# Cross attention with two heads per 128 rows: whole fp32 keys and queries, scores on 64-row tiles of both heads in turn

### Which function is being tuned?

```python
q = (lat @ Wq).reshape(b, n, 16, 64).transpose(0, 2, 1, 3)        # b 4, n 512
k, v = jnp.split(ctx @ Wkv, 2, axis=-1)                            # 1024 context rows
k = apply_rope(k.reshape(b, s, 16, 64).transpose(0, 2, 1, 3), cos, sin)
v = v.reshape(b, s, 16, 64).transpose(0, 2, 1, 3)
attn = jnp.clip(jnp.einsum('bhnd,bhsd->bhns', q, k) * 64 ** -0.5, -11.0, 11.0)
out = jnp.einsum('bhns,bhsd->bhnd', jax.nn.softmax(attn, axis=-1), v)
```

### What was edited?

Keys and queries stay whole in fp32. Two heads share the 128 rows of a turned key tile, so a piece is turned in one group of four transposes; the splits, the copy of the queries by DMA and the sum `acc_s` are gone. Scores are fp32 matmuls over 64 rows, one for each head and key tile. Cross attention runs over 32 steps of two key tiles; each of a step's two PSUM banks holds one head's scores of both tiles. GpSimd adds up the first head's probabilities and VectorE the second's, and the matmuls with ones take both sums. The pieces left to be made in cross attention, the queries, reciprocals and normalisation stand at other places.

```diff
-    key = m.sb("key", [P, HALF, XD])
-    key_hl = m.sb("key_hl", [P, 2, HALF, 2, XD])
+    key = m.sb("key", [P, 2, HALF, XD])
...
-    UNITS = plan((12, NO, NO, NO, NO, 0, 3), (13, NO, NO, NO, NO, 5, 7), (14, 13, 14, NO, NO, 20, 21), (15, 23, 23, NO, NO, 28, 30))
+    UNITS = plan((12, NO, NO, NO, NO, 0), (13, NO, NO, NO, NO, 2), (14, 5, 6, NO, NO, 9), (15, 10, 11, NO, NO, 14))
...
-            for a in range(2):
-                mine, other = slice(a * XD, (a + 1) * XD), slice((1 - a) * XD, (2 - a) * XD)
-                sp.dma_start(q2[other, p % 2, a].bitcast(F32), q2[mine, p % 2, a].bitcast(F32)).then_inc(q_dup[p % 2], 16)
...
-            pool.tensor_tensor(key_hl[:, i % 2, :, 1, :], key[:], key_hl[:, i % 2, :, 0, :], ALU.subtract).then_inc(klo_done, 1)
...
+        def turn_keys(i):
...
+            for c in range(HPAIRS):
+                mm = pe.transpose(ps[:, turned_bank(i), c * P:(c + 1) * P], key[:, i % 2, 2 * c:2 * c + 2].rearrange("p a d -> p (a d)"), ident[:])
...
-            for a in range(2):
-                h = 2 * (p % (XP // 2)) + a
-                for part_q in range(2):
-                    mm = pe.matmul(ps[:, u % S_RING, a * NQ:(a + 1) * NQ], k_t[:, h, kt * P:(kt + 1) * P], q2[:, p % 2, a, part_q, :],
-                                   start=(part_q == 0), stop=(part_q == 1))
+            for kk in range(2):
+                keys_at = slice((2 * j + kk) * P, (2 * j + kk + 1) * P)
+                for a in range(2):
+                    mine = slice(a * XD, (a + 1) * XD)
+                    mm = pe.matmul(ps[:, (2 * d + a) % S_RING, kk * NQ:(kk + 1) * NQ], k_t[mine, pair, keys_at], q2[mine, p % 2, :],
+                                   start=True, stop=True)
...
-            for a in range(2):
-                mm = pe.matmul(ps[a * XD:(a + 1) * XD, QD_BANK, NQ:2 * NQ], ones[:], src[:, a * NQ:(a + 1) * NQ], start=first, stop=last)
+            for kk in range(2):
+                for a in range(2):
+                    mm = pe.matmul(ps[a * XD:(a + 1) * XD, QD_BANK, NQ:2 * NQ], ones[:], sources[a][:, kk * NQ:(kk + 1) * NQ],
+                                   start=(first and kk == 0), stop=(last and kk == 1))
...
-            for a in range(2):
-                mine = slice(a * XD, (a + 1) * XD)
-                act.copy(q2[mine, p % 2, a, 0, :], ps[mine, QD_BANK, 0:NQ]).then_inc(q2hi_done, 1)
+            act.copy(q2[:, p % 2, :], ps[:, QD_BANK, 0:NQ]).then_inc(q2_done, 1)
...
-            dve.tensor_tensor(key_hl[:, i % 2, :, 0, :].bitcast(F32R), rot_a[:].rearrange("p h a d -> p h (a d)"),
-                              rot_b[:].rearrange("p h a d -> p h (a d)"), ALU.add).then_inc(khi_done, 1)
...
+        for b in range(2 * ND):
+            d, a = divmod(b, 2)
+            p, j = divmod(d, JS)
+            dve.wait_ge(exp2_done, b + 1)
+            dve.tensor_scalar(probs_2[:, b % PROBS], probs_2[:, b % PROBS], CLIP_HI, CLIP_LO, ALU.min, ALU.max).then_inc(clip_done, 1)
+            if a and j and d < ND - 1:
+                dve.wait_ge(clip_done, b + 1)
+                if j == 1:
+                    dve.wait_ge(den2_mm, p)
+                    dve.tensor_tensor(acc_d[:], probs_2[:, (b - 2) % PROBS], probs_2[:, b % PROBS], ALU.add).then_inc(accd_done, 1)
+                else:
+                    dve.wait_ge(accd_done, p * ADDS + j - 1)
+                    dve.tensor_tensor(acc_d[:], acc_d[:], probs_2[:, b % PROBS], ALU.add).then_inc(accd_done, 1)
+            if a == 0 and j == 3 and p:
+                invert(p - 1, 0)
+            if a and j == 3 and p:
+                invert(p - 1, 1)
                 normalise_cross(p - 1)
```

More of the change, by code:

```diff
@@ L67 @@
 CLIP_HI, CLIP_LO = float(np.exp(CLIP)), float(np.exp(-CLIP))
-S_RING, PROBS = 3, 6
-ADDS = CT // 2 - 1
+JS = CT // 2
+ND = XP * JS
+HPAIRS = XP // 2
+S_RING, PROBS = 3, 8
+ADDS = JS - 1
 NE, TOPK, HID = 8, 2, 352
@@ L235, in decoder_layer @@
          "attn_wo": ([P, QUADS, D], F32)},
-        {"k_t1": ([P, HALF, CS], F32R), "val_1": ([P, CT, HW], F32), "w_q": ([P, KC, INNER], F32), "q2": ([P, 2, 2, 2, NQ], F32R),
+        {"k_t1": ([P, HPAIRS, CS], F32), "beside_1": ([P, HPAIRS, CS], F32), "val_1": ([P, CT, HW], F32), "w_q": ([P, KC, INNER], F32), "q2": ([P, 2, NQ], F32),
          "probs_2": ([P, PROBS, 2 * NQ], F32), "acc_d": ([P, 2 * NQ], F32), "acc_p": ([P, 2 * NQ], F32),
-         "acc_s": ([P, 2 * NQ], F32), "rec": ([P, NQ], F32), "o_norm_2": ([P, XP, NQ], F32), "lat_t": ([P, KC, NQ], F32)},
+         "rec": ([P, NQ], F32), "o_norm_2": ([P, XP, NQ], F32), "lat_t": ([P, KC, NQ], F32)},
     )
     (kst, qst, r_sb, v, rel_x, bias, sc, probs_1, probs_t, o_1, w_o, k_t1, val_1, w_q, q2,
-     probs_2, acc_d, acc_p, acc_s, rec, o_norm_2, lat_t) = (places[n] for n in (
+     probs_2, acc_d, acc_p, rec, o_norm_2, lat_t) = (places[n] for n in (
          "kst", "qst", "r_sb", "v", "rel_x", "bias", "sc", "probs_1", "probs_t", "o_1",
-         "attn_wo", "k_t1", "val_1", "w_q", "q2", "probs_2", "acc_d", "acc_p", "acc_s", "rec", "o_norm_2", "lat_t"))
+         "attn_wo", "k_t1", "val_1", "w_q", "q2", "probs_2", "acc_d", "acc_p", "rec", "o_norm_2", "lat_t"))
     early = w_o[:].rearrange("p g d -> p (g d)")
@@ L270, in decoder_layer @@
         "c_st croot_done cvar_done clog_done crs_done c_norm c_mm ct_done chi_done clo_done")
[L272 to L279, removed]
+    whi_done, wlok_done, wlov_done, kk_mm, vv_mm, rot_done, key_done, kt_done, vv_done, kt_mm = m.sems(
+        "whi_done wlok_done wlov_done kk_mm vv_mm rot_done key_done kt_done vv_done kt_mm")
+    lat_mm, latt_done, x1b_done, q2_mm, q2_done, s2_mm, exp2_done, clip_done, pv2_mm = m.sems(
+        "lat_mm latt_done x1b_done q2_mm q2_done s2_mm exp2_done clip_done pv2_mm")
+    accd_done, accp_done, den2_mm, rec_done, on_done, y2_mm, res2_done = m.sems(
+        "accd_done accp_done den2_mm rec_done on_done y2_mm res2_done")
     xt_mm, xt_done, gate_mm, gexp_done, weight_done, wt_mm, wt_done, wb_mm, rt_done = m.sems(
@@ L358, in kv, with turned_bank, acc_count @@
         return half, t, (k_t0, k_t1)[half], (val_0, val_1)[half]
-    def acc_count(u):
-        p, kt = divmod(u, CT)
-        return p * ADDS + max(kt // 2, 1)
+    def turned_bank(i):
+        return V_BANK if i in LATE else KT_BANK
+    def acc_count(v):
+        p, j = divmod(v // 2, JS)
+        return p * ADDS + max(j, 1)
     def low_context(eng, i):
@@ L457, in _ @@
         sp.dma_start(w_q[:], io["xWq"].rearrange("(c p) n -> p c n", p=P)).then_inc(wq2_in, 16)
-        for p in range(XP):
-            sp.wait_ge(q2lo_done, 2 * p + 2)
-            for a in range(2):
-                mine, other = slice(a * XD, (a + 1) * XD), slice((1 - a) * XD, (2 - a) * XD)
-                sp.dma_start(q2[other, p % 2, a].bitcast(F32), q2[mine, p % 2, a].bitcast(F32)).then_inc(q_dup[p % 2], 16)
[L465 to L477, removed]
+        sp.wait_ge(kk_mm, PIECES)
+        sp.dma_start(xw_o[:], io["xWo"].rearrange("(c p) n -> p c n", p=P)).then_inc(wo2_in, 16)
+        sp.wait_ge(pv2_mm, ND // 2)
+        sp.dma_start(gate[:], io["gateT"].rearrange("(c p) e -> p c e", p=P)).then_inc(gate_in, 16)
+        sp.dma_start(e_bias[:], io["ebias"].rearrange("(a n) -> a n", a=1).broadcast_to([P, NE])).then_inc(gate_in, 16)
+        sp.dma_start(s_up[:], io["supT"].rearrange("(c p) n -> p c n", p=P)).then_inc(shared_in, 16)
+        hid0 = 0
+        for j, n in enumerate(HCH):
+            sp.dma_start(s_down[0:n, j, :], io["sdownT"][hid0:hid0 + n]).then_inc(shared_in, 16)
+            hid0 += n
         for t in range(QT):
@@ L521, in keys @@
             pool.wait_ge(rot_done, i + 1)
-            pool.wait_ge(klo_done, i)
-            pool.tensor_tensor(key[:], rot_a[:].rearrange("p h a d -> p h (a d)"),
+            if i >= 2:
+                pool.wait_ge(kt_mm, i - 1)
+            pool.tensor_tensor(key[:, i % 2], rot_a[:].rearrange("p h a d -> p h (a d)"),
                                rot_b[:].rearrange("p h a d -> p h (a d)"), ALU.add).then_inc(key_done, 1)
-            pool.wait_ge(key_done, i + 1)
-            pool.wait_ge(khi_done, i + 1)
-            pool.tensor_tensor(key_hl[:, i % 2, :, 1, :], key[:], key_hl[:, i % 2, :, 0, :], ALU.subtract).then_inc(klo_done, 1)
         keys(0)
@@ L569, in _ @@
             hid0 += n
[L570 to L576, removed]
-                else:
-                    pool.wait_ge(accp_done, p * ADDS + kt // 2 - 1)
-                    pool.tensor_tensor(acc_p[:], acc_p[:], probs_2[:, u % PROBS], ALU.add).then_inc(accp_done, 1)
-            for what, i in UNITS.get(u - 1, ()):
+        for d in range(ND):
+            p, j = divmod(d, JS)
+            b = 2 * d
+            if j and d < ND - 1:
+                pool.wait_ge(clip_done, b + 1)
+                if j == 1:
+                    pool.wait_ge(den2_mm, p)
+                    pool.tensor_tensor(acc_p[:], probs_2[:, (b - 2) % PROBS], probs_2[:, b % PROBS], ALU.add).then_inc(accp_done, 1)
+                else:
```

(199 more changed lines are left out.)

70 lines of the change are left out of this document (12 added, 58 removed).

### What does the profiler show before the change?

The page is one execution under the profiler, slowest core; times in us unless marked ns, Lnnn a source line. Parts: engine busy times, 40 slices in busy tenths (PEclk is TensorE's granted clock), DMA queues, the critical chain, the costliest instruction groups (busy, mean ns, idle before and its releaser), DMA issues.

```text
span 284.6 us, 5027 instructions; the slowest of 8 cores (272.6 to 284.6 us)
## 1 busy us (share of the span) xinstructions
PE 254.0 (89%) x1652; PEld 181.7 (64%) x1652; DVE 195.7 (69%) x410; ACT 141.2 (50%) x302; POOL 114.4 (40%) x112
## 2 busy tenths in 40 slices
PE   5919698989998999999999999999896999998981
PEld 5517586767876887877766656665554766675860
DVE  2264585868878785376897898989383376757555
ACT  1253458868797855345655344445151333213481
POOL 5413665334816042325952352737060232600360
PEclk9978799999999999999999999999796899999996
DMA  6989967589986703001011010174859130000001
GB/s 153 229 165 188 200 177 240 136 287 272 271 262 213 208 2 150 0 2 36 1 40 36 3 38 0 39 101 71 217 69 220 24 71 0 2 0 0 2 1 37
DMA packets 22328, 29.63 MB, mean 104 GB/s; under 512 B 4000, under 2 KB 16000, under 8 KB 22304
## 3 DMA queue, kind: packets, MB, share of 16 engines
q1 hardware_dynamic: 20688, 26.17, 34.4%
q0 software_dynamic: 1616, 3.15, 7.4%
HBM read 20.40 MB, written 8.13 MB: 100 GB/s over the span
## 4 chain that ended last, share of the span: by engine, by line
PE 54%; DMA 18%; DVE 12%; issue 5%; ACT 5%; POOL 3%; SPq 2%; DVEq 0%; ACTq 0%; POOLq 0%
PE ps L663 9%; PE ps L884 9%; PE ps L903 8%; DMA q<-q 5%; PE ps L701 4%; PE ps L739 4%; DMA scratch_r<-r_sb 3%; DMA ctx_in<-in_ctx 3%; DMA scratch_q<-q_hl 3%; PE ps L844 3%; DMA qst<-scratch_q 2%; PE ps L929 2%; PE ps L753 2%; PE ps L986 2%; DMA bias<-scratch_r 2%
## 5 line engine op out<-in xcount | busy, mean ns | idle before, releaser
L1221 ACT ACTIVATE probs<-ps 128x512 f32<-128x512 f32 x64 | 38.3, 598 | 61.3 <-PE ps L884 61.1
L884 PE MATMUL ps<-q,k_t 128*128 128x256 f32 x256 | 49.2, 316 | 4.0 <-DMA q<-q 4.0
L884 PEld LDWEIGHTS ps<-q,k_t 128*128 128x128 f32 x256 | 36.7, 195 | 22.1 <-issue 16.2
L523 POOL TENSOR_TENSOR key<-rot_a,rot_b 128x512 f32<-128x512 f32 x16 | 25.1, 1570 | 63.3 <-DVE rot_b L1337 63.3
L1490 DVE TENSOR_SCALAR probs<-probs 128x512 f32<-128x512 f32 x64 | 34.0, 535 | 23.3 <-ACT probs L1221 22.9
L903 PE MATMUL ps<-probs,val 128*64 128x256 f32 x256 | 43.0, 417 | 0.5 <-DVE probs L1490 0.4
L663 PE MATMUL ps<-w_hi,c_hi 128*128 128x512 f32 x64 | 28.6, 446 | 0.5 <-DVE c_lo L368 0.5
L579 POOL TENSOR_TENSOR acc_p<-acc_p,probs 128x512 f32<-128x512 f32 x16 | 20.5, 1282 | 20.3 <-DVE probs L1490 20.3
L1368 DVE CUSTOM_DVE_ANT_0 sc<-ps,bias 128x512 f32<-128x512 f32 x32 | 21.7, 681 | 6.9 <-PE ps L727 4.1
L663 PE MATMUL ps<-w_lo,c_hi 128*128 128x512 f32 x64 | 25.7, 401 | 0.0
L663 PE MATMUL ps<-w_hi,c_lo 128*128 128x512 f32 x64 | 25.6, 401 | 0.0
(11 more groups left out here) (177 smaller groups left out, 466.3 us busy)
## 6 DMA issues: line engine op xcount, KB each, us to landing
scratch_r<-r_sb SPq DMA_DIRECT2D x8, 512.0 KB, 5.2
scratch_r<-r_sb SPq DMA_DIRECT2D x8, 384.0 KB, 3.5
bias<-scratch_r SPq DMA_DIRECT2D x8, 384.0 KB, 4.0
stage<-in_xWkv SPq DMA_DIRECT2D x4, 512.0 KB, 8.3
bias<-scratch_r SPq DMA_DIRECT2D x8, 256.0 KB, 5.4
q<-q SPq DMA_DIRECT2D x16, 128.0 KB, 2.3
kst<-k_hl SPq DMA_DIRECT2D x12, 128.0 KB, 5.9
moe_up<-in_upT POOLq DMA_DIRECT2D x4, 352.0 KB, 6.8
```

The source lines that it names most:

```text
L523: pool.tensor_tensor(key[:], rot_a[:].rearrange("p h a d -> p h (a d)"), rot_b[:].rearrange("p h a d -> p h (a d)"), ALU.add).then_inc(key ...
L884: mm = pe.matmul(ps[:, u % S_RING, a * NQ:(a + 1) * NQ], k_t[:, h, kt * P:(kt + 1) * P], q2[:, p % 2, a, part_q, :], start=(part_q == 0), ...
L1221: act.activation(probs_2[:, u % PROBS], ps[:, u % S_RING, :], ACT.Exp, scale=XD ** -0.5).then_inc(exp2_done, 1)
```

### How fast was the old version?

| what | before |
|---|---|
| median of 3 runs | 284.22 us (284.13 to 285.49) |
| profiled execution, span of the slowest core (core 1) | 284.6 us |
| spans of the other cores | 272.6 to 281.3 us |
| TensorE busy | 254.0 us (89%) |
| VectorE busy | 195.7 us (69%) |
| ScalarE busy | 141.2 us (50%) |
| GpSimd busy | 114.4 us (40%) |
| mean granted TensorE clock, core 1 | 0.956 |

### What was expected?

TensorE was taken to set the pace in cross attention. Savings of 8 (waits and clock) + 4 (scores) + 4 + 3 (transposes), minus 4.7 (denominators) and 5 (late queries), gave 9 to 10 us saved: 274.5 us, between 266 and 283.

### What happened to the run time?

The edit cost 6.5% of the run time.

The changed kernel took 302.03 us (median of 4, 300.57 to 304.61) against 284.37 us before (median of 4): a ratio of 1.0646, 95% interval 1.057 to 1.0722. The profiled execution has a span of 299.3 us on core 1 against 284.6 us. Ratios and medians leave out executions in a slower state of the chip; beside the last two experiments only two of the kernel before are left (283.7 and 285.96 us), so for these no ratio is given and medians are compared.

The account below looks back on a forecast made before the run.

Parts of the forecast that it names:

- about 1 us in each of five pairs, 5 us: Cross attention: next pair's queries wait on TensorE for reciprocals moved to the last key pair; 5 us lost.
- about 4 us as won back: Cross attention: granted clock at 0.83 and 0.77 over 20 us recovers without the query copy; roughly 4 us saved.
- the waits for the copied queries: Cross attention: TensorE's two idle waits for late copied queries go with the copy; 4.0 us saved.
- 1.16 us in place of 2 x 0.67: Cross-attention scores: 64-row tiles side by side make a key-tile pair cheaper; 6 us over 32 pairs, taken as 4 us.
- The rival named as strongest: Cross-attention scores: 64-row tiles take turns, 2.12 us per key-tile pair, +25 us, about 303 us; chance one in ten.
- The transposes that were dropped: Sixteen groups of 0.59 us go: seven from 117 us on save 4 us, nine in self attention 3 us.
- The denominators: Denominator matmuls on two separate sums, twice as many: 7 x 0.58 + 0.6 = 4.7 us lost.
- The end: After the last score matmul: 0.6 us lost, the addend in the denominators' 7 x 0.58 + 0.6 = 4.7 us.

Follow-up runs that it names:

- the last two experiments: Changed kernel with GpSimd's additions cut to 8 columns: 275.4 us; kernel with earlier reciprocals and doubled sum buffers, scoring one head's tiles first: 271.6 us.
- the kernel without the waits: Changed kernel with reciprocals in the third step and two sets of sum buffers: 270.86 us, ratio 0.9498 to the kernel before.

### Why was the prediction wrong?

The prediction was 274.5 us; measured were 302.03 us, 6.5% slower than before. The main cause is that TensorE waits for VectorE's reciprocals before it can make the next queries, 18.7 us in five waits, and that its clock falls behind them. With only the sum buffers doubled and the reciprocals placed one step earlier the kernel took 270.9 us, 0.950 of the time before: 0.115 of that time, 33 us, hung on this one dependence.

- **The step that failed: "about 1 us in each of five pairs, 5 us" for the late reciprocals.** The place and the number of the waits were right, five of them ahead of the queries; the size was 3.7 us each. The estimate counted two clips and an addition ahead of the reciprocals, and put nothing for a VectorE that is held before them or slowed meanwhile. It was both: from the denominators to the second reciprocal it needed 7.8 us, where TensorE had about 5 us of other work. First, there is one sum buffer on each of two engines, and the first addition of a pair now waits until the denominator matmuls of the pair before have read it. These are issued in the third step, while the addition is due after the second: VectorE sat idle 24.3 us for it, and then had a backlog. Doubling the buffers alone brought the waits from 18.7 to 6.1 us and the time to 275.8 us. Placing the reciprocals earlier alone brought them to 3.0 us, with 6.6 us of new waits for clips, and 283.6 us. Second, GpSimd and VectorE now add at the same moments, the halves of one step, where they had added even and odd key tiles in turn. VectorE's running addition went from 0.76 to 1.31 us. With GpSimd's additions cut to 8 columns it fell to 0.82 us, VectorE's way to 5.3 us, and the kernel took 275.4 us. Each of the three edits alone took back all or more of the 18 us, since each shortens the same waits, none longer than 1.4 us then, and with them the fall of the clock goes; so the gains do not add up.
- **The clock was put on the wrong side.** The forecast took about 4 us as won back, since the waits for the copied queries would go. (It left out the stretch from 220 to 230 us at 0.89, about 1 us more.) They went, but longer ones came. Five waits of 3.7 us on average lowered the granted clock in eight of ten stretches of 10 us between 150 and 250 us to between 0.66 and 0.96. With six useless matmuls ahead of each late query, and nothing else altered, the clock stayed at 1.00 and the kernel gained 10 us (ratio 1.0296 instead of 1.0646). With waits of at most 1.4 us the clock stayed at 1.00 without filler.
- **The tensor work became cheaper, by other terms than those forecast.** For the scores of two key tiles the forecast had 1.16 us in place of 2 x 0.67 and took 4 us as saved. The step takes 1.06 us. But 0.67 us was not the price of every key tile before: of the 39 score rows at the full clock in its chain 18 take 0.47 to 0.49 us, and all have a mean of 0.58, so that the saving is about (1.16 - 1.06) x 32 = 3 us. The 4 us came out nearly right with both prices too high. The weighing, which the forecast left as it was, went from 1.16 to 1.01 us a step, 0.15 x 32 = 5 us, now that four of its matmuls follow each other.
- **The rival named as strongest gave nearly the measured time for a reason that is not there.** It said 303 us, with 64-row tiles that take turns at 2.12 us a step. The step takes 1.06 us, and its records begin in twos, 0.007 us apart. The Trainium skill, "TensorE: Matmul & The Clock Gate", section "Why this matters for your kernels", has matmuls on distinct row groups run concurrently. The trace agrees. That neighbours in the program's order must be on distinct rows it does not bear out: with both tiles of one head first, where only the middle two are such neighbours, the step takes 1.07 us and its records begin in twos as well.
- **The other terms.** The transposes that were dropped, 7 us in the forecast: the first score matmul starts 4.4 us earlier, but this start moves by as much between kernels that are the same up to there, so what they gave is not shown. The denominators: a set of matmuls takes 0.86 to 1.04 us at the full clock instead of 0.43 to 0.58, about 3 us more for seven pairs where 4 were counted. The end, from the last score matmul on, became 6.7 us longer where 0.6 us were counted: 2.6 us of this stay in the kernel without the waits, the rest is VectorE's backlog there and the lower clock.

Without its 5 us for the late queries the forecast's sum is 14.3 us, and the version without the waits is 14 us faster than before. That the two meet is in part luck, as the weighing gave 5 us that nobody counted and the end took 2 us more than was counted. The change as made lost these 14 us and 18 us more to one dependence.

### What carries over to other kernels?

When a change makes a consumer read a buffer directly, instead of a sum or copy made from it, count how long that buffer now stays held, and look for the in-order engine that will stop at it: a second buffer was worth 0.103 of the time here, 29 us, and there was room for it. When two engines share out additions, count the time of both together where they add at the same moment: with the additions in turn VectorE's running one took 0.76 us, side by side 1.31 us. When two instructions are moved behind others on an in-order engine, add up that engine's whole queue from the event that frees it, and not only the instructions in between. A wait of the tensor engine costs more than its own length once it is long enough to bring the clock down, so price it with what follows it at the lower level.

### What did the runs show of the hardware?

- A wait of 3.7 us on average before the queries was followed by stretches at 0.66 to 0.96 of the full clock (a granted clock of 0.5 is 1.2 GHz, 1.0 is 2.4 GHz); five waits of up to 1.4 us were not, and neither were gaps of 3.7 us of which unused matmuls filled 2.9 us.
- GpSimd and VectorE hold each other up when both add 128x512 fp32 tiles at the same time. VectorE's addition takes 0.69 us where it begins first and 1.31 us on average as the running one, GpSimd's 1.72 us where it begins just behind VectorE's and 1.32 us otherwise; VectorE's running one takes 0.82 us on average when GpSimd's is 8 columns wide. The Trainium skill, "SBUF — State Buffer", section "Who interferes with whom", says that a VectorE instruction with two SBUF inputs contends with a GpSimd instruction that reads SBUF, and that the order of issue decides which of the two blocks. The trace agrees: an addition of VectorE that begins 0.04 us ahead of one of GpSimd takes 0.69 us and the other 1.78 us, and one that begins 0.3 us behind takes 1.65 us, 1.53 us of it as "issue" in the chain.
- Fp32 matmuls over 64 rows run two at a time: four of 256 columns take 1.06 us, as two over 128 rows do, and their records begin in twos, 0.007 to 0.013 us apart, whether or not neighbours in the program's order are on different rows.
